# A new order of the calls in each engine's step of a Mamba2 block

## The edit

The calls of the four `step` functions are put in another order. No call, operand, size, buffer or wait is added or removed. GpSimd's list is written one step later (calls of t-1 and t-2 where it had t and t-1). A call such as `taps(t, 9, 12)` is in places divided into two, `taps(t, 9, 11)` and `taps(t, 11, 12)`, with other calls between. The lists of TensorE and ScalarE whole, those of VectorE and GpSimd in part:

```diff
# TensorE
 def step(t):
     project_out(t - 1, 1)
-    off(t, 0)
     x_turn(t, 0)
     exponents(t, 0, 1)
-    project_u(t, 1)
+    off(t, 0)
+    project_z(t, 0)
+    project_z(t, 1)
     state(t, 0)
-    project_z(t, 0)
+    diag(t, 0)
     y_turn(t, 0)
-    project_z(t, 1)
-    diag(t, 0)
     project_z(t, 2)
     project_z(t, 3)
-    x_turn(t, 1)
     off(t, 1)
-    g_and_b(t, 1)
-    exponents(t, 1, 0)
+    project_u(t, 1)
     project_dt(t)
     project_u(t, 3)
+    x_turn(t, 1)
+    exponents(t, 1, 0)
+    g_and_b(t, 1)
+    decays(t)
+    state(t, 1)
     diag(t, 1)
-    state(t, 1)
     exponents(t, 1, 1)
-    decays(t)
+    g_and_b(t, 2)
     off(t, 2)
+    state(t, 2)
+    exponents(t, 2, 0)
     y_turn(t, 1)
-    exponents(t, 2, 0)
-    g_and_b(t, 2)
     diag(t, 2)
-    state(t, 2)
+    project_u(t, 2)
     x_turn(t, 2)
+    g_and_b(t, 3)
     exponents(t, 2, 1)
+    off(t, 3)
     mean(t)
-    project_u(t, 2)
-    off(t, 3)
     y_turn(t, 2)
-    g_and_b(t, 3)
     exponents(t, 3, 0)
     project_u(t, 4)
+    diag(t, 3)
+    state(t, 3)
     x_turn(t, 3)
+    exponents(t, 3, 1)
     project_out(t, 0)
-    exponents(t, 3, 1)
-    state(t, 3)
-    diag(t, 3)
+    g_and_b(t + 1, 0)
     y_turn(t, 3)
+    exponents(t + 1, 0, 0)
     var(t)
-    g_and_b(t + 1, 0)
-    exponents(t + 1, 0, 0)
     project_u(t + 1, 0)
 steps(pe, step)
# ScalarE
         last.then_inc(sem["tap_made"], 1)
 def step(t):
-    taps(t - 1, 13, 16)
-    turned(t - 1, 3)
+    rstd_of(t - 1)
     taps(t - 1, 16, 17)
-    rstd_of(t - 1)
-    exps(t, 0, 0)
+    rms_of(t, 0)
     taps(t - 1, 17, 18)
-    rms_of(t, 0)
-    xn_upper(t)
+    normalise(t, 0)
     exps(t, 0, 1)
-    normalise(t, 0)
     silu_x(t, 0)
     silu_z(t, 0)
-    turned(t, 0)
     silu_x(t, 1)
     silu_z(t, 1)
+    xn_upper(t)
     silu_x(t, 2)
+    silu_z(t, 2)
+    turned(t, 0)
     silu_x(t, 3)
+    silu_z(t, 3)
     silu_bc(t)
-    silu_z(t, 2)
-    silu_z(t, 3)
     to_exp(t)
+    taps(t, 0, 2)
     exps(t, 1, 0)
+    taps(t, 2, 3)
     rms_of(t, 1)
-    taps(t, 0, 3)
+    decays(t)
+    exps(t, 1, 1)
     normalise(t, 1)
-    exps(t, 1, 1)
     taps(t, 3, 5)
-    decays(t)
+    exps(t, 2, 0)
+    turned(t, 1)
     taps(t, 5, 6)
-    turned(t, 1)
-    exps(t, 2, 0)
     rms_of(t, 2)
-    softplus(t)
+    taps(t, 6, 7)
     normalise(t, 2)
-    taps(t, 6, 7)
     exps(t, 2, 1)
     taps(t, 7, 9)
+    split_mid(t)
+    softplus(t)
     turned(t, 2)
-    split_mid(t)
     exps(t, 3, 0)
     rms_of(t, 3)
-    taps(t, 9, 12)
     square(t)
+    taps(t, 9, 11)
     exps(t, 3, 1)
+    taps(t, 11, 12)
     normalise(t, 3)
-    taps(t, 12, 13)
+    taps(t, 12, 14)
+    turned(t, 3)
+    taps(t, 14, 15)
+    exps(t + 1, 0, 0)
+    taps(t, 15, 16)
 steps(act, step)
# VectorE
         last.then_inc(sem["conv_step"], 1)
 def step(t):
-    convolve(t - 1, 22, 24)
-    sum_y(t - 1, 3)
-    small(t, 0)
-    convolve(t - 1, 24, 25)
+    convolve(t - 1, 25, 26)
     turned_rest(t - 1, 3)
-    convolve(t - 1, 25, 26)
-    masked(t, 0, 0)
     convolve(t - 1, 26, 27)
+    convolve(t, 0, 1)
     finish(t - 1, 1)
+    convolve(t, 1, 2)
+    off_scale(t, 0)
+    convolve(t, 2, 3)
     x_tokens(t, 0)
-    convolve(t, 0, 1)
+    convolve(t, 3, 4)
     x_skip(t, 0)
-    convolve(t, 1, 2)
+    convolve(t, 4, 5)
+    new_state(t, 0)
+    convolve(t, 5, 6)
+    sum_y(t, 0)
+    convolve(t, 6, 7)
     masked(t, 0, 1)
-    convolve(t, 2, 3)
-    off_scale(t, 0)
-    convolve(t, 3, 5)
+    convolve(t, 7, 9)
     turned_rest(t, 0)
-    convolve(t, 5, 7)
-    new_state(t, 0)
-    convolve(t, 7, 8)
-    sum_y(t, 0)
-    convolve(t, 8, 11)
+    off_scale(t, 1)
+    convolve(t, 9, 10)
+    dt_bias_add(t)
+    convolve(t, 10, 13)
     x_tokens(t, 1)
-    dt_bias_add(t)
-    off_scale(t, 1)
     small(t, 1)
-    convolve(t, 11, 12)
+    convolve(t, 13, 14)
     masked(t, 1, 0)
...
# GpSimd
         last.then_inc(sem["tap_added"], 1)
 def step(t):
-    add_taps(t - 1, 0, 1)
+    add_taps(t - 2, 11, 12)
+    decayed_x(t - 2, 3)
+    add_taps(t - 2, 12, 13)
+    norm(t - 1)
+    skip(t - 1, 0)
+    dt_end(t - 2)
+    add_taps(t - 2, 13, 14)
+    decayed_x(t - 1, 0)
+    add_taps(t - 2, 14, 16)
+    gate(t - 1, 0)
+    decayed_state(t - 1, 1)
+    xn_lower(t - 1)
+    skip(t - 1, 1)
+    add_taps(t - 1, 0, 2)
+    decayed_x(t - 1, 1)
+    decayed_state(t - 1, 2)
     gate(t - 1, 1)
-    add_taps(t - 1, 1, 2)
     skip(t - 1, 2)
...
```

More of the change, by code:

```diff
@@ L974, in step @@
             def step(t):
-                convolve(t - 1, 22, 24)
-                sum_y(t - 1, 3)
-                small(t, 0)
-                convolve(t - 1, 24, 25)
+                convolve(t - 1, 25, 26)
                 turned_rest(t - 1, 3)
-                convolve(t - 1, 25, 26)
-                masked(t, 0, 0)
                 convolve(t - 1, 26, 27)
+                convolve(t, 0, 1)
                 finish(t - 1, 1)
+                convolve(t, 1, 2)
+                off_scale(t, 0)
+                convolve(t, 2, 3)
                 x_tokens(t, 0)
-                convolve(t, 0, 1)
+                convolve(t, 3, 4)
                 x_skip(t, 0)
-                convolve(t, 1, 2)
+                convolve(t, 4, 5)
[3 more added lines that the diff above has]
+                convolve(t, 6, 7)
                 masked(t, 0, 1)
-                convolve(t, 2, 3)
-                off_scale(t, 0)
-                convolve(t, 3, 5)
+                convolve(t, 7, 9)
                 turned_rest(t, 0)
-                convolve(t, 5, 7)
-                new_state(t, 0)
-                convolve(t, 7, 8)
-                sum_y(t, 0)
-                convolve(t, 8, 11)
+                off_scale(t, 1)
+                convolve(t, 9, 10)
+                dt_bias_add(t)
+                convolve(t, 10, 13)
                 x_tokens(t, 1)
-                dt_bias_add(t)
-                off_scale(t, 1)
                 small(t, 1)
-                convolve(t, 11, 12)
+                convolve(t, 13, 14)
                 masked(t, 1, 0)
                 x_skip(t, 1)
+                new_state(t, 1)
                 sum_y(t, 1)
-                convolve(t, 12, 13)
-                new_state(t, 1)
-                convolve(t, 13, 14)
+                convolve(t, 14, 15)
+                small(t, 2)
                 masked(t, 1, 1)
                 off_scale(t, 2)
-                convolve(t, 14, 15)
-                small(t, 2)
                 convolve(t, 15, 16)
+                new_state(t, 2)
+                convolve(t, 16, 17)
                 turned_rest(t, 1)
@@ L1018, in step @@
                 x_tokens(t, 2)
-                new_state(t, 2)
+                convolve(t, 17, 18)
                 x_skip(t, 2)
-                convolve(t, 16, 17)
-                center(t)
                 masked(t, 2, 1)
+                convolve(t, 18, 19)
                 off_scale(t, 3)
                 small(t, 3)
+                convolve(t, 19, 20)
+                center(t)
                 turned_rest(t, 2)
-                convolve(t, 17, 19)
                 masked(t, 3, 0)
+                convolve(t, 20, 21)
                 x_tokens(t, 3)
+                convolve(t, 21, 22)
+                new_state(t, 3)
                 x_skip(t, 3)
-                convolve(t, 19, 21)
+                masked(t, 3, 1)
                 finish(t, 0)
-                new_state(t, 3)
-                masked(t, 3, 1)
-                convolve(t, 21, 22)
+                convolve(t, 22, 23)
+                small(t + 1, 0)
+                convolve(t, 23, 24)
+                sum_y(t, 3)
+                convolve(t, 24, 25)
+                masked(t + 1, 0, 0)
             steps(dve, step)
@@ L1160, in step @@
             def step(t):
-                add_taps(t - 1, 0, 1)
+                add_taps(t - 2, 11, 12)
[14 more added lines that the diff above has]
+                decayed_state(t - 1, 2)
                 gate(t - 1, 1)
-                add_taps(t - 1, 1, 2)
                 skip(t - 1, 2)
-                add_taps(t - 1, 2, 3)
-                decayed_state(t - 1, 2)
-                add_taps(t - 1, 3, 4)
+                add_taps(t - 1, 2, 4)
                 gate(t - 1, 2)
-                add_taps(t - 1, 4, 6)
+                decayed_state(t - 1, 3)
                 decayed_x(t - 1, 2)
-                decayed_state(t - 1, 3)
-                add_taps(t - 1, 6, 7)
+                add_taps(t - 1, 4, 8)
+                skip(t - 1, 3)
+                add_taps(t - 1, 8, 9)
                 split_lo(t - 1)
-                add_taps(t - 1, 7, 9)
-                skip(t - 1, 3)
-                add_taps(t - 1, 9, 12)
+                decayed_state(t, 0)
+                add_taps(t - 1, 9, 11)
                 gate(t - 1, 3)
[L1178 to L1191, removed]
             steps(pool, step)
```

## What the kernel has to compute

```python
xn = layernorm_over_channels(x) * ln_w + ln_b          # (8, 256, 64, 64)
z, xBC, dt = split(einsum('bchw,dc->bdhw', xn, in_proj_w))   # 512, 640, 8 channels
xBC = silu(depthwise_conv3x3(xBC, conv_w) + conv_b)
xs, Bm, Cm = xBC as tokens                              # 4096 tokens per image
dt = softplus(dt + dt_bias);  A = -exp(A_log)
Y_diag = einsum('bcqhn,bcshn,bhcqs,bcshp->bcqhp', Cc, Bc, Ldec, Xc)  # in a chunk
states, prev = ...                                      # state carried from chunk to chunk
Y_off  = einsum('bcqhn,bchpn,bhcq->bcqhp', Cc, prev, exp(Acs))
y = (Y_diag + Y_off + D * xs) * silu(z)
y = y * rsqrt(mean(y * y) + 1e-5) * rms_w
return x + y @ out_proj_w.T
```

## The kernel as it stood

| | before |
|---|---|
| median of 3 runs | 2852.57 us (2850.82 to 2852.62) |
| the profiled execution's own time | 2850.96 us |
| span of its trace | 2849.2 us |
| granted TensorE clock, mean | 0.989 of full |
| busy: DVE | 2646.5 us (93%) |
| busy: POOL | 2587.4 us (91%) |
| busy: PE | 2551.4 us (90%) |
| busy: ACT | 2486.2 us (87%) |
| chain that ended last | POOL 36%, issue 25%, PE 17%, ACT 12%, DVE 7% |

### One profiled run, no edit

One profiled execution on the slowest core, in us unless ns is written; L12 is line 12 of the kernel. 1 busy time (PEld: TensorE's weight loads), 2 busy tenths in 40 slices (PEclk: granted clock), 3 DMA queues, 4 the chain that ended last, 5 costly groups with the idle time before them and its releaser, 6 DMA issues.

```text
span 2849.2 us, 70975 instructions
## 1 busy us (share of the span) xinstructions
PE 2551.4 (90%) x20997; PEld 1533.5 (54%) x21251; DVE 2646.5 (93%) x4561; ACT 2486.2 (87%) x4904; POOL 2587.4 (91%) x2474
## 2 busy tenths in 40 slices
PE   2689999999999999999999899999999999999987
PEld 1355555555555555555555555555555555555554
DVE  5799999999999999999999999999999999999985
ACT  2698998998998999988998899998998998998885
POOL 3799999999999999999999999999999999999983
PEclk8899999999999999999999999999999999999998
DMA  1010110110110110110110110110110110110000
GB/s 54 24 39 25 47 47 25 47 48 25 47 47 26 47 47 25 47 48 25 47 47 25 48 47 25 47 47 26 47 47 25 47 48 25 47 47 25 32 32 31
DMA packets 78753, 110.71 MB, mean 39 GB/s; under 512 B 28912, under 2 KB 28912, under 8 KB 78192
## 3 DMA queue, kind: packets, MB, share of 16 engines
q1 hardware_dynamic: 78320, 105.63, 11.7%
HBM read 68.86 MB, written 33.55 MB: 36 GB/s over the span
## 4 chain that ended last, share of the span: by engine, by line
POOL 36%; issue 25%; PE 17%; ACT 12%; DVE 7%; SPq 2%; POOLq 1%; ACTq 0%; DVEq 0%; DMA 0%
POOL acc L1157 12%; POOL yb L1079 9%; POOL xc L1079 5%; POOL xd L1079 5%; PE m_ps L327 4%; PE m_ps L405 3%; DVE acc L971 3%; ACT pr L718 3%; PE u_ps L353 3%; POOL sd L1079 2%; PE y_ps L458 2%; ACT yb L647 2%; PE a_ps L353 2%; POOL xn L1079 1%; DVE em L896 1%
## 5 line engine op out<-in xcount | busy, mean ns | idle before, releaser
L1157 POOL TENSOR_TENSOR acc<-acc,pr 128x504 f32<-128x504 f32 (+4 forms) x1104 | 1229.2, 1117 | 88.3 <-ACT pr L718 57.8
L971 DVE SCALAR_TENSOR_TENSOR acc<-u_ps,cw_sb,acc 128x504 f32<-128x504 f32 (+5 forms) x1656 | 1137.1, 692 | 21.8 <-issue 6.5
L718 ACT ACTIVATE pr<-a_ps,cw_sb 128x504 f32<-128x504 f32 (+2 forms) x1024 | 648.0, 675 | 62.7 <-POOL acc L1157 62.0
L405 PE MATMUL m_ps<-ynt,wo_sb 128*128 128x512 f16 x1536 | 355.5, 381 | 36.3 <-ACT rstd L572 32.8
L896 DVE SCALAR_TENSOR_TENSOR em<-d_ps,gm_btok 128x512 f32<-128x512 f32 x512 | 348.5, 681 | 17.9 <-ACT d_ps L626 15.1
L458 PE MATMUL y_ps<-st,ct 128*128 128x256 f32 x992 | 266.0, 391 | 96.5 <-DVE st L929 49.4
L1079 POOL TENSOR_TENSOR yb<-yb,z 128x512 f32<-128x512 f32 x256 | 326.6, 1276 | 20.5 <-DVE yb L913 20.5
L1079 POOL TENSOR_TENSOR yb<-yb,dx 128x512 f32<-128x512 f32 x256 | 327.1, 1278 | 5.6 <-DVE yb L905 5.5
L626 ACT ACTIVATE d_ps<-d_ps 128x512 f32<-128x512 f32 x512 | 298.3, 583 | 22.0 <-PE d_ps L419 14.4
L470 PEld LDWEIGHTS y_ps<-xdt,em 128*64 128x64 f32 x8192 | 266.9, 138 | 77.4 <-issue 67.5
L470 PE MATMUL y_ps<-xdt,em 128*64 128x64 f32 x8192 | 292.5, 224 | 7.4 <-DMA sum_q<-pieces 4.2
(11 more groups left out here) (134 smaller groups left out, 5398.5 us busy)
## 6 DMA issues: line engine op xcount, KB each, us to landing
xb<-in_x SPq DMA_DIRECT2D x64, 512.0 KB, 4.2
xr<-in_x SPq DMA_DIRECT2D x64, 512.0 KB, 4.1
out<-xr SPq DMA_DIRECT2D x64, 512.0 KB, 3.5
sum_s<-pieces SPq DMA_DIRECT2D x1536, 1.0 KB
sum_q<-pieces SPq DMA_DIRECT2D x1536, 1.0 KB
z<-in_w_in SPq DMA_DIRECT2D x1, 1160.0 KB, 5.2
z<-in_w_out SPq DMA_DIRECT2D x1, 512.0 KB, 6.0
cw_sb<-in_conv_w SPq DMA_DIRECT2D x1, 22.5 KB, 4.9
```

Of the source, the lines that this page charges most:

```text
L405: last = pe.matmul(m_ps[:, 0, :], wo_sb[:, a, k, m * P:(m + 1) * P], ynt[:, n.j % 2, b, k, :], start=i + k == 0, stop=i == len(SPLIT) - 1 ...
L718: last = act.activation(pr[:, add % NPR, r:r + nr, u0:u1], src[:, r:r + nr, u0:u1], ACT.Copy, scale=w)
L971: last = dve.scalar_tensor_tensor(dst, src[:, r:r + nr, u0:u1], w, dst, ALU.mult, ALU.add)
L1157: last = pool.tensor_tensor(dst, dst, pr[:, q % NPR, r:r + nr, u0:u1], ALU.add)
```

## Forecast, written ahead of the run

The prediction took VectorE, the fullest engine, as the floor, with at most 4.3% to gain. A third of its named 2.6% of waits, 24 us off 2852.57, gave 2828 us, range 2790 to 2868.

## Measured

New time over old: 0.9708, so faster.

| | before | after |
|---|---|---|
| median | 2851.7 us (2850.45 to 2852.62, 4 runs) | 2768.29 us (2767.41 to 2769.56, 4 runs) |
| the profiled execution's own time | 2850.96 us | 2768.36 us |
| span of its trace | 2849.2 us | 2766.6 us |
| busy DVE / POOL / PE / ACT | 2646.5 / 2587.4 / 2551.4 / 2486.2 us | 2613.4 / 2585.9 / 2547.7 / 2494.4 us |
| mean granted TensorE clock | 0.989 | 0.989 |

The new order is faster: the ratio of the times is 0.9708, with an interval of 0.9691 to 0.9725. That is 83.4 us, or 1.30 us in each of 64 steps.

What follows compares the result with a forecast made beforehand.

Steps and rivals of the forecast that it cites:

- VectorE's share sets a floor, 4.3%: Program body: VectorE, busy 382.70 of 400 us, limits any order's gain to 17.3 us in 400, or 4.3%.
- The removed waits: VectorE's waits for turned x (24.4), rounded y (16.6) and output projection (10.4), 51.4 us in 2000, can shrink.
- ScalarE's wait for the turned y: ScalarE's largest wait, 106.9 us, mainly at turned(t, 2), which now stands behind softplus and split_mid.
- TensorE's for the Ln: TensorE's 62.7 us wait at project_out(t-1, 1) for the Ln freeing the m_ps bank; rstd_of now opens ScalarE's step.
- One reason given: In TensorE's list, y_turn(t, 2) was said no longer to stand behind project_u and off; no size given.
- a third of VectorE's named 2.6%, 24 us: Whole kernel: a third of VectorE's three waits is gained, about 0.86% of 2852.57 us, as other gaps take some back.
- the chain to GpSimd's taps gets slack: The chain from TensorE over ScalarE to GpSimd's taps gets slack in each step; no size given.
- The way to the other side, a stall at `new_state`: project_z(t, 0) and (t, 1) ahead of state(t, 0) may stall VectorE: about 2880 us; slower by over 0.2%, chance 0.24.

## Looking back

### Why the direction was right and the size was wrong

**The main cause.** In the kernel before, the step was set by a closed path over GpSimd and ScalarE: GpSimd from the first tap that it adds to the end of `norm`, without a gap, 25.31 us; ScalarE from `xn_upper`, which waited for `norm`, to the second tap, without a gap, 17.13 us; and GpSimd waiting for that tap. That is 42.44 us, in a step of 42.61. With 0.75 us taken out of ScalarE's part by leaving out most of two of its activations, no call reordered, the kernel fell from 2852.3 to 2818.2 us, and GpSimd's wait for the tap from 39.6 us in 2000 to 1.4. The new order brings the work on the path down to 38.9 us (28.62 and 10.29), since it puts `xn_upper` behind four silu calls and the first taps ahead of `exps` and `rms_of`. Putting `xn_upper` alone back ahead of those silu calls closed the path again: 44.81 us around, waits at both corners, 2986.6 us in all.

**How far this is shown.** That this path set the step of the kernel before is shown by shortening it. That alone brought 34 of the 83 us; then another limit, at 42.05 us a step, took over, and which it is was not found. Which of the other moves brought the remaining 49 us was not taken apart. In the new order two partial undos each cost time: five dependent pairs of taps in VectorE's list 23.6 us, GpSimd's state call moved ahead 31.4 us.

**"The change moves no work off any engine, so VectorE's share sets a floor, 4.3%."** The floor itself moved. VectorE's busy time went from 40.89 to 40.36 us a step with the same instructions. Most of that is the order of its taps: five of eight neighbouring pairs of dependent taps were parted, and with five such pairs put back into the new order it was 40.79 us. In the kernel before, though, VectorE was not the limit at all: with the pairs parted and little else changed, the time was 2852.0 us against 2852.6. The Trainium skill, page "Perfetto Trace Analysis", section "Identifying the Most-Contended Engine", says to take the engine with the highest occupancy first. Here that was VectorE at 96%, and relieving it alone moved nothing; in the new order the five pairs put back cost 23.6 us.

**The removed waits.** VectorE's waits for the turned x, for the rounded y and for the output projection were said to shrink: 51.4 us in 2000 became 14.7. The first two did, from 24.4 and 16.6 us to nothing and 1.7; the third did not, 10.4 became 13.0. ScalarE's wait for the turned y fell from 106.9 to 44.9 us over the span, and TensorE's for the Ln from 62.7 to 40.9, as said. One reason given was misread: in the new list `project_u(t, 2)` and `off(t, 3)` still stand ahead of `y_turn(t, 2)`, only with other calls between.

**"I take a third of VectorE's named 2.6%, 24 us."** This is the step that failed. It priced the change by the idle time of the fullest engine and cut that to a third because GpSimd has little idle time of its own. The change brought 83.4 us, 2.9%, more than those three waits whole, and GpSimd's idle time itself fell, from 21.3 to 11.7 us of 400. The prediction did say that the chain to GpSimd's taps gets slack, but gave that no price; shortening the path over that tap was worth 34 us by itself. GpSimd's two waits, 45.9 and 39.6 us in 2000, one in every step, and ScalarE's for `norm`, 43.4, were not used. The one for the tap and the one for `norm` were the corners of the closed path. GpSimd's other wait, for the new state, was slack: taken away by itself it came back as 41.1 us at the next call, and the time stayed at 2852.2 us.

**The way to the other side, a stall at `new_state`.** It did not come: after the change VectorE has no wait at `new_state` in its waits from 600 to 2600 us. Losses of this kind are real in this kernel, however. Moving a call of ScalarE in the old order made it slower by 1.6% and, with another call, by 2.1%: each time a call behind the moved one came later and another engine waited for it.

### What to carry to other kernels

When four engines are all over 90% busy in a loop, follow the idle times around until they close: a stretch without a gap on one engine, a wait, a stretch on the next, back to the start. If their sum is the step, only what shortens that sum counts, until the next such path takes over (here after 34 us of the 48 that 0.75 us in 64 steps would give), and waits outside it are slack, however regular. Test it by shrinking an operation inside it: moving a call delays others, and two plausible single moves here were slower by 1.6 and 2.1%.

### What the runs showed of the hardware

TensorE's granted clock can fall within a step of a kernel in which TensorE is 93% busy (1866.95 of 2000 us). With ScalarE's first taps moved ahead in the old order, TensorE stood still for VectorE, 1.23 us and soon after 0.78 us. The slices of 4 us with 3.41 and 2.77 us of TensorE work were followed by one with a mean clock of 0.68, between the two levels of 1.2 and 2.4 GHz, in which the same four matmuls of `off` took 2.07 us instead of 1.13. In the kernel before, the slices at 1408 and 1412 us had 2.93 and 3.43 us of work and stayed at 1.00. What makes the difference was not tested.

On VectorE, a tap that adds to the result of the one just before it starts 0.78 to 0.79 us after it, and a call between the two can start after 0.65. The Trainium skill, page "VectorE: DVE Perf Modes", section "The DRAIN you can't avoid", reports that a semaphore after each of eight copies costs nothing beside one after the last. No run here repeats that. The taps here, each of which also needs the result of the one before, start about 0.13 us later than an independent call does.
